# Linear attention: key-value sums and their products with queries over 36 columns for each group of four heads instead of all 144

**Profile.** One profiled execution on the slowest core, in us unless ns is written; L12 is line 12 of the kernel. 1 busy time (PEld: TensorE's weight loads), 2 busy tenths in 40 slices (PEclk: granted clock), 3 DMA queues, 4 the chain that ended last, 5 costly groups with the idle time before them and its releaser, 6 DMA issues. The chain is left out here.

```text
span 2441.5 us, 38445 instructions
## 1 busy us (share of the span) xinstructions
PE 1935.7 (79%) x11700; PEld 1424.5 (58%) x11700; DVE 1623.3 (66%) x4344; ACT 1215.7 (50%) x2077; POOL 639.4 (26%) x626
## 2 busy tenths in 40 slices
PE   3999999838754999979999999929944877549990
PEld 2676676625433777746666666618833766437770
DVE  4777777649876555547777777627756766536766
ACT  2565655426533445436666666508832222138870
POOL 3111222229721000010011111125650023321662
PEclk9999999969966999979999999959975999869995
DMA  6233343323100000000011111026731000022753
GB/s 201 67 113 108 112 146 125 124 99 147 80 32 29 1 9 9 9 22 19 22 32 30 30 30 30 23 77 213 242 110 59 5 26 26 31 100 94 219 189 105
DMA packets 74268, 191.94 MB, mean 79 GB/s; under 512 B 14780, under 2 KB 33119, under 8 KB 64816
## 3 DMA queue, kind: packets, MB, share of 16 engines
q1 hardware_dynamic: 55104, 125.34, 16.3%
q0 software_dynamic: 19056, 65.29, 7.7%
HBM read 105.04 MB, written 57.72 MB: 67 GB/s over the span
## 5 line engine op out<-in xcount | busy, mean ns | idle before, releaser
L1043 ACT ACTIVATE L_attn_probs<-L_attn_SE 128x384 f32<-128x384 f32 (+1 forms) x640 | 334.7, 533 | 349.3 <-PE L_attn_SE L847 176.6
L1149 DVE TENSOR_REDUCE L_attn_mx<-L_attn_SM 128x1 f32<-128x256 f32 (+3 forms) x1024 | 398.4, 434 | 128.4 <-PE L_attn_SM L814 64.8
L346 POOL TENSOR_TENSOR rstd<-ve,m_half 128x4 f32<-128x4 f32 x48 | 51.8, 1079 | 1127.3 <-DVE ve L340 1127.2
L823 PE MATMUL L_attn_SE<-L_attn_qm_st,L_attn_k_head 128*128 128x256 f32 (+2 forms) x1024 | 322.8, 382 | 4.1 <-DVE L_attn_qm_st L1169 1.9
L814 PE MATMUL L_attn_SM<-L_attn_k_head,L_attn_q_st 128*128 128x256 f32 (+2 forms) x1024 | 313.2, 380 | 9.8 <-DVE L_attn_mx L1149 9.0
L2671 POOL DMA_INDIRECT token_y<-L_ffn_ytok,L_ffn_home x184 | 197.8, 1075 | 216.8 <-DVE L_ffn_ytok L2850 172.3
L814 PEld LDWEIGHTS L_attn_SM<-L_attn_k_head,L_attn_q_st 128*128 128x128 f32 x1024 | 192.6, 196 | 56.5 <-DVE L_attn_mx L1149 29.6
L2909 DVE TENSOR_TENSOR L_ffn_h_lo<-L_ffn_h,L_ffn_h_hi 128x512 fp32r<-128x512 f32 x216 | 151.6, 702 | 103.8 <-ACT L_ffn_h_hi L2764 100.3
L823 PEld LDWEIGHTS L_attn_SE<-L_attn_qm_st,L_attn_k_head 128*128 128x128 f32 x1024 | 189.7, 195 | 36.2 <-ACT L_attn_probs L1043 20.8
L2763 ACT ACTIVATE L_ffn_h<-L_ffn_H,L_ffn_ew 128x512 f32<-128x512 f32 x216 | 149.5, 692 | 93.1 <-PE L_ffn_H L468 86.0
L889 PE MATMUL L_attn_OT<-L_attn_probs,L_attn_vals 128*32 128x256 f32 (+3 forms) x2048 | 152.2, 404 | 1.3 <-ACT L_attn_probs L1043 1.2
(11 more groups left out here) (427 smaller groups left out, 4697.0 us busy)
## 6 DMA issues: line engine op xcount, KB each, us to landing
L_ffn_ew<-split_w SPq DMA_DIRECT2D x47, 1026.5 KB, 6.5
split_w<-es_both POOLq DMA_DIRECT2D x17, 1026.5 KB, 5.7
slot_x<-es_zero POOLq DMA_DIRECT2D x8, 2080.0 KB, 9.1
L_attn_k_head<-L_attn_k_st SPq DMA_DIRECT2D x256, 64.0 KB, 2.0
L_ffn_wt<-L_ffn_weight_rows SPq DMA_DIRECT2D x8, 2048.0 KB, 7.0
x_tok<-x_new SPq DMA_DIRECT2D x48, 256.0 KB, 2.3
L_ffn_xs<-slot_x SPq DMA_DIRECT2D x46, 260.0 KB, 2.8
es_raw<-in_L_ffn_w POOLq DMA_DIRECT2D x17, 514.5 KB, 6.4
```

The source lines that it names most:

```text
L823: mm = pe.matmul(SE[s % NSE][:, col:col + nb * P], k_head[g][:, r, a * P:(a + 1) * P], qm_st[g % 2][:, b0 * P:(b0 + nb) * P], start=not wi ...
L1043: act.activation(probs[(g * N + s) % NP][:, lo:hi], SE[s % NSE][:, lo:hi], ACT.Exp).then_inc(exp_done, 1)
L1149: last = dve.tensor_reduce(mx[:, GH * g + r, a:a + 1], SM[s % 2][:, used:used + nu * P], AX.X, ALU.max)
```

**Old kernel.**

| what | before |
|---|---|
| median of 3 timed executions | 2433.78 us |
| lowest, highest | 2431.04, 2447.71 us |
| profiled execution: its own time | 2443.34 us |
| profiled execution: span | 2441.5 us |
| PE (TensorE matmul) busy | 1935.7 us, 79% |
| PEld (weight load) busy | 1424.5 us, 58% |
| DVE (VectorE) busy | 1623.3 us, 66% |
| ACT (ScalarE) busy | 1215.7 us, 50% |
| POOL (GpSimd) busy | 639.4 us, 26% |

**Computes.**

```python
def _spherical_features(x, projection):
    x_norm = x / (jnp.linalg.norm(x, axis=-1, keepdims=True) + 1e-08)
    proj = jnp.einsum('bhsd,hfd->bhsf', x_norm, projection)
    return jax.nn.relu(proj) + YAT_EPS
...
Qp = _spherical_features(Q, projection)
Kp = _spherical_features(K, projection)
KV = jnp.einsum('bhsf,bhsd->bhfd', Kp, V)
QKV = jnp.einsum('bhsf,bhfd->bhsd', Qp, KV)
K_sum = jnp.sum(Kp, axis=2)
normalizer = jnp.einsum('bhsf,bhf->bhs', Qp, K_sum)[..., None]
normalizer = jnp.maximum(normalizer, 1e-06)
out = QKV / normalizer
out = jnp.transpose(out, (0, 2, 1, 3)).reshape(b, s, EMBED_DIM)
return out @ Wo + bo
```

**Modification.** The values get their ones beside each head's eight channels (9 columns a head). The sums and the outputs of a group are computed over the 36 columns of its own four heads; the sums of all four groups go to one bank (144 columns), one VectorE instruction masks them, and the outputs of the groups stand side by side in PSUM instead of being added there.

```diff
@@ -1664,7 +1664,8 @@
     dram = net.dram["L3_attn"]
     FEATS = 32
     FW = GH * FEATS
-    VW = D + HEADS
+    HW = DH + 1
+    GW, VW = GH * HW, HEADS * HW
     YAT = 0.1
     WQ, WK, WV, WO, WP = 0, P, 2 * P, 3 * P, 4 * P
     WIDTH = WP + GROUPS * FW
@@ -1683,7 +1684,7 @@
         ps = lambda n: ctx.enter_context(nc.psum_tensor(f"lin_{n}", [P, CH], F32))
         sem = lambda n: ctx.sem(f"lin_{n}")
         w = Weights(nc, ctx, net, "L3_attn", WIDTH)
-        own = sb("own", [P, GROUPS, VW])
+        own = sb("own", [P, GW])
         qkv_t = [sb(f"qkv_t{i}", [P, CH]) for i in range(3)]
         sq = [sb(f"sq{i}", [P, CH]) for i in range(2)]
         ss, nrm, nrm_e, rinv = (sb("ss", [P, 2 * NB * HEADS]), sb("nrm", [P, 2 * NB * HEADS]),
@@ -1693,10 +1694,10 @@
         normed = [sb(f"normed{i}", [P, CH]) for i in range(2)]
         n_hi = [sb(f"n_hi{i}", [P, CH], F32R) for i in range(2)]
         n_lo = [sb(f"n_lo{i}", [P, CH], F32R) for i in range(2)]
-        vals = sb("vals", [P, NB, VW])
+        vals = sb("vals", [P, NB, HEADS, HW])
         k_feat = sb("k_feat", [P, NB, GROUPS * FW])
         q_feat = sb("q_feat", [P, GROUPS, CH])
-        kv = sb("kv", [P, GROUPS, VW])
+        kv = sb("kv", [P, GROUPS, GW])
         den, rden = sb("den", [P, NB, HEADS]), sb("rden", [P, NB, HEADS])
         attn = sb("attn", [P, CH])
         a_hi, a_lo = sb("a_hi", [P, CH], F32R), sb("a_lo", [P, CH], F32R)
@@ -1726,7 +1727,7 @@
 
             @block.gpsimd
             def _(pool):
-                pool.memset(vals[:, :, D:VW], 1.0).then_inc(ones_made, 1)
+                pool.memset(vals[:, :, :, DH:HW], 1.0).then_inc(ones_made, 1)
 
                 gate.pool_begin(pool)
                 norm.pool_root(pool, 0)
@@ -1813,18 +1814,18 @@
                     wait(pe, attn_ready, 2 * c)
                     for g in range(GROUPS):
                         for j in range(NB):
-                            mm = pe.matmul(KV[g // 2][:, (g % 2) * VW:(g % 2 + 1) * VW], k_feat[:, j, g * FW:(g + 1) * FW],
-                                           vals[:, j, :], start=j == 0, stop=j == NB - 1)
-                        if g % 2:
-                            mm.then_inc(kv_full, 1)
+                            mm = pe.matmul(KV[1][:, g * GW:(g + 1) * GW], k_feat[:, j, g * FW:(g + 1) * FW],
+                                           vals[:, j, GH * g:GH * (g + 1), :], start=j == 0, stop=j == NB - 1)
+                    mm.then_inc(kv_full, 1)
 
                 def outputs(c):
-                    pe.wait_ge(kv_ready, 2 * c + 2)
+                    pe.wait_ge(kv_ready, c + 1)
                     pe.wait_ge(qf_ready, GROUPS * (c + 1))
                     for j in range(NB):
                         for g in range(GROUPS):
-                            mm = pe.matmul(KV[j // 2][:, (j % 2) * VW:(j % 2 + 1) * VW], q_feat[:, g, j * P:(j + 1) * P],
-                                           kv[:, g, :], start=g == 0, stop=g == GROUPS - 1)
+                            at_g = (j % 2) * VW + g * GW
+                            mm = pe.matmul(KV[j // 2][:, at_g:at_g + GW], q_feat[:, g, j * P:(j + 1) * P],
+                                           kv[:, g, :], start=True, stop=True)
                         if j % 2:
                             mm.then_inc(o_full, 1)
 
@@ -1906,8 +1907,8 @@
                     act.wait_ge(ss_ready, c + 1)
                     act.activation(root[:], ss[:], ACT.Sqrt).then_inc(root_ready, 1)
                     act.wait_ge(turned, 3 * c + 3)
-                    wait(act, kv_full, 2 * c)
-                    act.activation(vals[:, :, 0:D], tile3(A[2][:]), ACT.Copy).then_inc(vals_ready, 1)
+                    wait(act, kv_full, c)
+                    act.activation(vals[:, :, :, 0:DH], A[2][:].rearrange("p (j h d) -> p j h d", j=NB, d=DH), ACT.Copy).then_inc(vals_ready, 1)
 
                 def normed_upper(c):
                     for i in range(2):
@@ -2008,23 +2009,22 @@
 
                 def own_heads(c):
 
+                    dve.wait_ge(kv_full, c + 1)
+                    dve.tensor_tensor(kv[:], KV[1][:, 0:VW].rearrange("p (g w) -> p g w", w=GW),
+                                      own[:].unsqueeze(1).broadcast_to([P, GROUPS, GW]), ALU.mult).then_inc(kv_ready, 1)
+
+                def outputs(c):
+
                     for i in range(2):
-                        dve.wait_ge(kv_full, 2 * c + i + 1)
-                        dve.tensor_tensor(kv[:, 2 * i:2 * i + 2, :], tile3(KV[i][:, 0:2 * VW], 2), own[:, 2 * i:2 * i + 2, :],
-                                          ALU.mult).then_inc(kv_ready, 1)
-
-                def outputs(c):
-
-                    for i in range(2):
-                        o3 = tile3(KV[i][:, 0:2 * VW], 2)
+                        o4 = KV[i][:, 0:2 * VW].rearrange("p (j h w) -> p j h w", j=2, w=HW)
                         dsl, rsl = den[:, 2 * i:2 * i + 2, :], rden[:, 2 * i:2 * i + 2, :]
                         dve.wait_ge(o_full, 2 * c + i + 1)
-                        dve.tensor_scalar(dsl, o3[:, :, D:VW], 1e-6, None, ALU.max).then_inc(o_stepped, 1)
+                        dve.tensor_scalar(dsl, o4[:, :, :, DH], 1e-6, None, ALU.max).then_inc(o_stepped, 1)
                         dve.wait_ge(o_stepped, 4 * c + 2 * i + 1)
                         dve.reciprocal(rsl, dsl).then_inc(o_stepped, 1)
                         dve.wait_ge(o_stepped, 4 * c + 2 * i + 2)
                         a4 = attn[:, i * 2 * P:(i + 1) * 2 * P].rearrange("p (j h d) -> p j h d", j=2, d=DH)
-                        dve.tensor_tensor(a4, o3[:, :, 0:D].rearrange("p j (h d) -> p j h d", d=DH),
+                        dve.tensor_tensor(a4, o4[:, :, :, 0:DH],
                                           rsl.unsqueeze(3).broadcast_to([P, 2, HEADS, DH]), ALU.mult).then_inc(attn_ready, 1)
 
                 def before():
@@ -3074,12 +3074,10 @@
         t[:, T_TOK:T_TOK + NB] = 2 * (np.arange(NB) * P + np.arange(P)[:, None] - CH)
         t[:, T_LE:T_LE + E * E] = (e8[None, :] <= e8[:, None]).reshape(-1)
         out[name + "_table"] = t
-    own = np.zeros((P, GROUPS, D + HEADS), f)
-    for g in range(GROUPS):
-        for p in range(P):
-            h = GH * g + p // QUAD
-            own[p, g, h * DH:(h + 1) * DH] = 1.0
-            own[p, g, D + h] = 1.0
+    own = np.zeros((P, GH, DH + 1), f)
+    for p in range(P):
+        own[p, p // QUAD] = 1.0
+    own = own.reshape(P, GH * (DH + 1))
     out["L3_attn_own"] = own
     return {n: np.ascontiguousarray(v) for n, v in out.items()}
 
```

**After the run.** Run time went up by 1.0%.

The changed kernel is slower by one per cent. Its median of 20 executions is 2462.09 us (2451.80 to 2478.11), against 2437.37 us for 20 of the kernel before (2429.05 to 2451.33, but for one execution of 10228.73 us); the ratio is 1.0104, with a 95% interval of 1.0086 to 1.0123.

The account below looks back on a forecast made before the run. VectorE was taken to set the pace in middle chunks, with little of TensorE's saving on the path; 2.5 us of masking plus 3 and 2.5 of waits, about 8 us off 2433.8, gave 2426 us, range 2414 to 2441.

Parts of the forecast that it names:

- The clock: Attention stage: no loss counted in the sum; a fall to 0.75 would give 2446 us; slower by over 1%: 0.04.
- The price of the clock: Attention stage at 0.75: the other 10 us of products on the path per chunk take 2.7 more, 20 us in all.
- a quarter of the columns halves the products' time: Key-value and output matmuls of a chunk: 36 columns for 144 cuts 8.76 us of TensorE to about 4.4.
- The 5.5 us of waits to be returned by shorter products: VectorE's waits: about 3 of 6.6 us before the mask, 2 to 3 of 3.9 before the denominators, come back.
- VectorE's own saving: Masking the key-value sums: one mask replaces two of 0.81 us, half a microsecond in 5 chunks, 2.5 us.
- VectorE, busy elsewhere, comes to these banks only when TensorE has filled them: Middle chunk: key-value matmuls end 2010.99, VectorE busy until 2012.65; outputs end about when wanted, saving 0 to 1 us.

**Why the prediction was wrong.**

The main cause: the narrow products cost TensorE its clock. In the attention stage the mean granted clock fell from 0.94 to 0.76 of full speed, and the stage grew from 232.0 to 253.7 us. With the products merely streamed over 144 columns again, everything else of the change kept, the clock was 0.94, the stage 229.2 us and the whole kernel level with the one before (ratio 0.9982, 0.9952 to 1.0011).

The forecast was 2426 us, in a range of 2414 to 2441, and within one per cent with a chance of 0.91. Measured were 2462.09 against 2437.37 us. Point by point:

- **The clock was put at nothing in the sum, and its risk was judged by the busy share. This is the step that failed.** The prediction called the clock the strongest way to the other side and worked it out for 0.75: 20 us lost against 8 saved, 2446 us. That lies above its own range, and yet slower by over 1% got a chance of 0.04. Its ground was a comparison. In a stretch ahead of this stage TensorE was busy for 16.83 of 30 us at a clock of 0.65, in this stage for 22.23 of 30 at 0.94, and a cut of 4.4 us of work a chunk would bring it near 18. The stretch at 0.65 held long waits, 9.67 us up to 1866.25 and 5.42 us up to 1877.45. The changed stage had no wait of TensorE over 3.0 us: its busy share rose, from 182.24 of 232.0 us to 212.68 of 253.7, and the clock fell all the same, from 0.94 to 0.76. Streaming the narrow products over 144 columns again raised it to 0.94, with the number of instructions unchanged.
- **The price of the clock was near, in part by luck.** Between the narrow and the widened products the stage differed by 24.5 us, where 20 had been priced for nearly the same fall. But the prediction had the 20 us come from the other products, 2.7 us a chunk. In the trace the largest share of the waits that grew, 14.9 us, is for the narrow outputs, which it had expected to be shorter; the waits for the turned norms and for the features of keys and queries grew by 7.0.
- **That a quarter of the columns halves the products' time was mis-sized.** The prediction let 8.76 us of sums and outputs a chunk fall to 4.4. The 16 matmuls of either kind in a chunk, 32 records in the trace, took 3.66 us over 36 columns even at the full clock, against 4.09 over 144, and 6.88 us at the low clock. At the full clock the two kinds could have saved about 0.9 us a chunk (2 x 0.43), and in this kernel they took longer instead: 83.1 us over the stage against 70.8. What stays for each record is its load of 128x128 weights; that this load sets the spacing is argued from the small effect of the columns, not shown by a run of its own. The Trainium skill states this floor in "TensorE: Matmul & The Clock Gate", section "LDWEIGHTS (loading the stationary operand)": a load takes its columns divided by 1.2, in ns, however few rows it has. That is an estimate of 107 ns for 128 columns; the spacing in the trace is near it at the full clock, with 114 ns from record to record, and is 215 ns at the low one, for which that section gives no second figure. The record of a single load is longer than either, 190 ns at the full clock and 333 at the low one, as successive records overlap.
- **The 5.5 us of waits to be returned by shorter products did not come.** The 3.9 us before the denominators became 18.8, and the 6.6 us before the mask 7.7. With the products streamed over 144 columns again, and the rest of the change kept, they were 3.0 and 7.1, so the rearrangement alone returns next to nothing of them.
- **VectorE's own saving was right in kind and size.** The prediction counted half a microsecond of masking less in five chunks, 2.5 us, though its own words grant only 0.3 us at least. The pair of masks of a chunk, 0.81 us, became one of 0.30 us, and VectorE's busy time in the stage fell from 154.66 to 151.73 us. With the products over 144 columns again, at the old clock, the stage was 2.8 us shorter than before; these are single profiles, so that agreement is no proof. Over the whole kernel it is too little for the runs to show.
- **That VectorE, busy elsewhere, comes to these banks only when TensorE has filled them held in the middle chunks for the sums, and for the outputs only while the clock was high.** It waited before the mask in the last chunk alone, in both kernels, as the prediction had placed it. For the outputs its waits went from five to ten, because they began at the low clock in all eight chunks; besides, it waited 5.5 us more for features of keys and queries, whose products the change leaves as they are.

**What to carry to other kernels.**

Before a product's moving side is narrowed, ask what its weight load costs: 32 records with full 128x128 float32 loads took 3.66 us over 36 columns and 4.09 over 144, so there was hardly a gain to be had. Then ask what else the columns do: those that were cut here added nothing to the result (in the outputs they were zeros, in the sums they were values that the mask then threw away), and in this kernel the clock of the stage fell from 0.94 to 0.76 without them. And do not judge the chance of such a fall by the busy share: here it rose, from 79% to 84%, while the clock fell.

**What was not expected of the hardware.**

- The section "What's actually happening" of "TensorE: Matmul & The Clock Gate" in the Trainium skill says that the clock follows how busy the engine has been of late. By the profile's own measure of busy this case differs: in the first chunk TensorE stayed busy without a gap through 6.88 us of 36-column products at 0.50, and over the stage 84% busy went with a clock of 0.76 (212.68 of 253.7 us), 79% with 0.94 (182.24 of 232.0). Nor was idle time needed: in the second chunk the clock fell while TensorE had been busy without a gap for five microseconds, towards the end of its sums over 36 columns. What the hardware counts as activity was not measured here; streaming the same products over 144 columns alone brought the clock back.
- The spacing of the 36-column records nearly doubles at the low clock, from 114 to 215 ns. At the full clock four times the columns lengthen it only to 128 ns.
- The mean answers by degrees: over the stage 0.76 with both kinds of product over 36 columns, 0.80 with both over 72, 0.84 and 0.86 with the sums or the outputs alone over 144, and 0.94 with both. In pieces of 2 us the clock is at 0.50 or 1.00 but for the pieces in which it changes, so the mean tells how long the low clock lasted.
